# Recurrent scan beside dense layers: state and scan input laid out by batch entry and position

### Which function is being tuned?

```python
def _L1_attn_ref(x, A, Bm, C, D, ln_w, ln_b, W1, b1, W2, b2):
    xB = jnp.einsum('bth,sh->tbs', x, Bm)
    xD = jnp.einsum('bth,oh->tbo', x, D)
    def step(state, inp):
        xb_t, xd_t = inp
        state = jnp.tanh(state @ A.T + xb_t)
        out = state @ C.T + xd_t
        return (state, out)
    final_state, outs = jax.lax.scan(step, state0, (xB, xD))
    out_seq = jnp.transpose(outs, (1, 0, 2))
    y = _layernorm(out_seq + x, ln_w, ln_b)
    h = jax.nn.gelu(jnp.einsum('bth,fh->btf', y, W1) + b1, approximate=False)
    ...

x = x + 0.5 * _L0_ffn_ref(_layernorm(x), ...)   # expert layer
x = x + _L0_attn_ref(_layernorm(x), ...)
x = x + 0.5 * _L0_ffn_ref(_layernorm(x), ...)   # expert layer
x = x + 0.5 * _L1_ffn_ref(_layernorm(x), ...)   # "a"
x = x + _L1_attn_ref(_layernorm(x), ...)        # the recurrence, then "r"
x = x + 0.5 * _L1_ffn_ref(_layernorm(x), ...)   # "z"
```

### What does the change do?

The state tiles and the scan inputs of a group (`nT["p"]`) are laid out as (s, t), batch entry first, in place of (t, s). The copy that fills the scan inputs becomes contiguous, and so do the weight operands of `mix_tiles`. The scan step reads its 4 state columns 128 elements (512 bytes) apart and the tanh writes them so. The scan's PSUM bank keeps the order (t, s): `input_product` reads contiguous columns and writes every fourth column of the bank.

```diff
+        def at_step(tile, t):
+            return tile[:, :].rearrange("p (s t) -> p t s", s=NB)[:, t, :]
...
                     if k == "p":
-                        dve.tensor_copy(nT[k][g % 2][:, :].rearrange("p (t s) -> p s t", s=NB),
-                                        src[:, :].rearrange("p (s t) -> p s t", s=NB)).then_inc(k_nT[k], 1)
+                        dve.tensor_copy(nT[k][g % 2][:, :], src[:, :]).then_inc(k_nT[k], 1)
...
-                    nc.tensor.matmul(scan[g % 2][0:STATE, part], rnnB[:, :], nT["p"][g % 2][:, part], start=(s == 0),
-                                     stop=False, skip_group_check=True)
+                    nc.tensor.matmul(scan[g % 2][0:STATE, :].rearrange("p (t s) -> p s t", s=NB)[:, s, :], rnnB[:, :],
+                                     nT["p"][g % 2][:, part], start=(s == 0), stop=False, skip_group_check=True)
...
                     dst = post_misc[:, s * 128:(s + 1) * 128]
-                    nc.tensor.matmul(dst, state[g % 2][0:STATE, :].rearrange("p (t s) -> p s t", s=NB)[:, s, :],
-                                     rnnC[:, :], start=True, stop=False)
-                    ins = nc.tensor.matmul(dst, nT["p"][g % 2][:, :].rearrange("p (t s) -> p s t", s=NB)[:, s, :],
-                                           rnnD[:, :], start=False, stop=True)
+                    part = slice(128 * s, 128 * (s + 1))
+                    nc.tensor.matmul(dst, state[g % 2][0:STATE, part], rnnC[:, :], start=True, stop=False)
+                    ins = nc.tensor.matmul(dst, nT["p"][g % 2][:, part], rnnD[:, :], start=False, stop=True)
...
-                        last = state[b][:, NB * (t - 1):NB * t] if t else state[1 - b][:, 512 - NB:512]
+                        last = at_step(state[b], t - 1) if t else at_step(state[1 - b], 127)
...
-                        nc.scalar.activation(state[b][0:STATE, NB * t:NB * (t + 1)], scan[b][0:STATE, NB * t:NB * (t + 1)],
+                        nc.scalar.activation(at_step(state[b], t)[0:STATE, :], scan[b][0:STATE, NB * t:NB * (t + 1)],
                                              ACT.Tanh).then_inc(s_tanh, 1)
```

More of the change, by code:

```diff
@@ L1295, in input_product, with mix_tiles @@
                     part = slice(128 * s, 128 * (s + 1))
-                    nc.tensor.matmul(scan[g % 2][0:STATE, part], rnnB[:, :], nT["p"][g % 2][:, part], start=(s == 0),
-                                     stop=False, skip_group_check=True)
-            def mix_tiles(pe, g, part):
-                if part == 0:
+                    nc.tensor.matmul(scan[g % 2][0:STATE, :].rearrange("p (t s) -> p s t", s=NB)[:, s, :], rnnB[:, :],
+                                     nT["p"][g % 2][:, part], start=(s == 0), stop=False, skip_group_check=True)
+            def mix_tiles(pe, g, pair):
+                if pair == 0:
                     pe.wait_ge(s_tanh, ONE + 128 * (g + 1))
@@ L1305, in mix_tiles @@
                     pe.wait_ge(k_h["a"], ONE + FC)
-                for s in (2 * part, 2 * part + 1):
+                for s in (2 * pair, 2 * pair + 1):
                     dst = post_misc[:, s * 128:(s + 1) * 128]
-                    nc.tensor.matmul(dst, state[g % 2][0:STATE, :].rearrange("p (t s) -> p s t", s=NB)[:, s, :],
-                                     rnnC[:, :], start=True, stop=False)
-                    ins = nc.tensor.matmul(dst, nT["p"][g % 2][:, :].rearrange("p (t s) -> p s t", s=NB)[:, s, :],
-                                           rnnD[:, :], start=False, stop=True)
-                if part:
+                    part = slice(128 * s, 128 * (s + 1))
+                    nc.tensor.matmul(dst, state[g % 2][0:STATE, part], rnnC[:, :], start=True, stop=False)
+                    ins = nc.tensor.matmul(dst, nT["p"][g % 2][:, part], rnnD[:, :], start=False, stop=True)
+                if pair:
                     ins.then_inc(s_out, 1)
```

### What does the profiler show before the change?

The page is one execution under the profiler, slowest core; times in us unless marked ns, Lnnn a source line. Parts: engine busy times, 40 slices in busy tenths (PEclk is TensorE's granted clock), DMA queues, the critical chain, the costliest instruction groups (busy, mean ns, idle before and its releaser), DMA issues.

```text
span 2223.6 us, 36427 instructions
## 1 busy us (share of the span) xinstructions
PE 1791.9 (81%) x13416; PEld 1288.1 (58%) x13416; DVE 1011.1 (45%) x3005; ACT 835.0 (38%) x2264; POOL 194.0 (9%) x314
## 2 busy tenths in 40 slices
PE   1889896848858688557887897998989989886866
PEld 1666675447546475545665565666666656655544
DVE  3666754775876778755542322332222222210101
ACT  1434342744546456422433323242232232323221
POOL 1212211001000010011111000010010000000000
PEclk8999997869879799677997557686585685866556
DMA  6000000000000000000000000000000000000000
GB/s 156 1 1 0 1 1 1 1 1 3 2 1 3 2 2 2 1 1 1 1 1 1 1 1 1 1 1 5 1 5 1 1 5 1 6 0 6 5 5 5
DMA packets 12015, 13.07 MB, mean 6 GB/s; under 512 B 1648, under 2 KB 10640, under 8 KB 11280
## 3 DMA queue, kind: packets, MB, share of 16 engines
q1 hardware_dynamic: 11840, 10.77, 1.8%
HBM read 8.67 MB, written 2.10 MB: 5 GB/s over the span
## 4 chain that ended last, share of the span: by engine, by line
issue 51%; POOL 3%; POOLq 2%; PE 0%; DVE 0%; ACT 0%; ACTq 0%; SPq 0%; DVEq 0%
POOL m_pairs L707 1%; POOLq L674 1%; POOL m_root_p L717 0%; POOL m_roots L698 0%; POOL m_root_r L717 0%; POOLq L716 0%; POOL m_root_a L717 0%; POOL m_root_z L717 0%; PE m_post_misc L1285 0%; PE m_up L1274 0%; POOLq L689 0%; POOLq L687 0%; POOL m_roots L691 0%; POOLq L685 0%; POOLq L682 0%
## 5 line engine op out<-in xcount | busy, mean ns | idle before, releaser
L1582 ACT ACTIVATE m_state<-m_scan 32x4 f32<-32x4 f32 x1024 | 166.1, 162 | 695.3 <-PE m_scan L1445 694.7
L1445 PEld LDWEIGHTS m_scan<-m_state,rnnA 128*32 128x32 f32 x2048 | 170.2, 129 | 343.6 <-ACT m_state L1582 192.0
L1445 PE MATMUL m_scan<-m_state,rnnA 128*32 128x4 f32 x2048 | 259.0, 197 | 106.2 <-ACT m_state L1582 106.2
L1222 PE MATMUL m_down<-moe,m_hT 128*128 128x128 f32 x1024 | 229.1, 374 | 3.1 <-DVE x_all L889 3.1
L889 DVE SCALAR_TENSOR_TENSOR x_all<-m_down,m_weight,x_all 128x128 f32<-128x128 f32 x256 | 71.9, 343 | 330.7 <-PE m_down L1222 330.7
L1222 PEld LDWEIGHTS m_down<-moe,m_hT 128*128 128x128 f32 x1024 | 183.7, 259 | 13.3 <-issue 7.4
L1212 PE MATMUL m_up<-m_x2T,moe 128*128 128x256 f32 x384 | 171.5, 554 | 1.6 <-ACT m_hT L1524 1.5
L2225 DVE TENSOR_TENSOR att_big<-at_ring,att_big 128x512 f16<-128x512 f32 x192 | 123.9, 685 | 50.5 <-ACT att_big L1907 49.7
L286 PEld LDWEIGHTS f_down<-moe,f_hT 128*128 128x128 f32 x1024 | 125.3, 194 | 28.0 <-issue 26.7
L1907 ACT ACTIVATE att_big<-at_ring 128x512 f16<-128x512 f32 x192 | 111.2, 596 | 67.8 <-PE at_ring L2040 66.0
L277 PE MATMUL f_up<-f_x2T,moe 128*128 128x512 f32 x256 | 123.9, 608 | 5.8 <-ACT f_hT L193 5.8
(11 more groups left out here) (332 smaller groups left out, 3173.1 us busy)
## 6 DMA issues: line engine op xcount, KB each, us to landing
x_all<-in_x SPq DMA_DIRECT2D x4, 512.0 KB, 6.0
moe<-in_moe SPq DMA_DIRECT2D x2, 1024.0 KB, 6.9
out<-x_all SPq DMA_DIRECT2D x8, 256.0 KB, 2.3
bin<-in_bin SPq DMA_DIRECT2D x2, 256.0 KB, 7.7
mlp<-in_mlp SPq DMA_DIRECT2D x2, 256.0 KB, 6.0
att_big<-in_att_wq SPq DMA_DIRECT2D x1, 512.0 KB, 11.0
att_big<-in_att_wk SPq DMA_DIRECT2D x1, 512.0 KB, 13.0
att_big<-in_att_wv SPq DMA_DIRECT2D x1, 512.0 KB, 14.9
```

The costliest lines, as they stand in the source:

```text
L1222: ins = nc.tensor.matmul(down[:, s * 128:(s + 1) * 128], hT[c % H_RING][:, s * 128:(s + 1) * 128], w2[:, c * 128:(c + 1) * 128], start=(c ...
L1445: nc.tensor.matmul(scan[b][0:STATE, NB * t:NB * (t + 1)], rnnA[:, :], last, start=False, stop=(t == 127), skip_group_check=True).then_inc( ...
L1582: nc.scalar.activation(state[b][0:STATE, NB * t:NB * (t + 1)], scan[b][0:STATE, NB * t:NB * (t + 1)], ACT.Tanh).then_inc(s_tanh, 1)
```

### How fast was the old version?

| what | value |
|---|---|
| device time, median of 3 runs | 2217.57 us (2214.38 to 2232.25) |
| the profiled execution's own time | 2225.43 us |
| its span in the profile | 2223.6 us |
| PE (TensorE products) busy | 1791.9 us, 81%, 13416 instructions |
| PEld (TensorE weight loads) busy | 1288.1 us, 58% |
| DVE (VectorE) busy | 1011.1 us, 45% |
| ACT (ScalarE) busy | 835.0 us, 38% |
| POOL (GpSimd) busy | 194.0 us, 9% |
| first and last scan step in the trace | 1125.0 us and 2177.2 us |

### What was predicted before the run?

It took 1,024 serial scan steps, paced by TensorE's own time or waiting for the tanh, with mixing products exposed between steps. 2217.6 - 20 (weight loads) + 4 (scan steps) + 2 (input product) gave about 2204 us, range 2187 to 2227.

### Faster or slower?

Change in run time: -6.7%.

The changed kernel took 2075.97 us (median of 4 runs, 2070.97 to 2213.28) against 2221.24 us before (2214.38 to 2232.25): ratio 0.9334, 95% interval 0.9278 to 0.939, some 145 us faster. Executions at half clock for far longer than the kernel's others are left out of all ratios here, two of the changed kernel's nine (2213 us) among them, and in the traced one of these two the clock falls inside the mixing products of all of the first six groups with the same contiguous weights, so the change makes such falls rarer and does not rule them out.

What follows compares the result with a forecast made beforehand.

Steps and rivals of the forecast that it cites:

- The place: Mixing products between two scan steps: nothing hides them, they outlast a step's round trip, so every ns lost is the kernel's.
- The direct saving: 128 mixing instructions lose their strided weight load: 0.12 to 0.19 us each, 15 to 24 us in all, taken as 20.
- by products of another layer: Same-width products with contiguous weights, 0.145 to 0.26 us each, against 0.33 to 0.38 us for a strided mixing instruction.
- The strided scan step: Each scan step reads four columns and writes four elements 512 bytes apart: at 4 ns a step, 4 us added.
- The forecast of 2 us for the input product: Input product, 64 instructions writing PSUM with a stride: perhaps 2 us added.
- The sum: Whole kernel: 2217.6 - 20 + 4 + 2, about 2204 us.
- in a slow stretch: Mixing products: two start 0.76 us after the two before, against 0.67; eight contiguous-weight products take 2.08 us, against 1.16.
- The range's lower end, 2187 us: Whole kernel: lower end of the range of 2187 to 2227 us, given 8 times in 10.
- The strongest case for the other side: Scan steps: stride paid in full every step, some 29 ns, 30 us in all, takes back the 20, ends at 2228 us.
- the sign: Products of the mixing products' width with contiguous weights: 1.16 us for eight, or 2.08 us in a slow stretch.

### Why the prediction of 2204 us was wrong

**What held.** The place was right: the mixing products stand between two scan steps, TensorE has nothing to put beside them, and their strided weights cost time. The direct saving was forecast at 20 us (15 to 24); at full clock a mixing instruction takes 0.21 us in place of 0.33, some 2 us less for the 16 of a group, 16 us for eight groups. That this lies in the forecast's range is in part luck: by products of another layer an instruction was to save 0.19 us at full clock and 0.12 at half, and it saves 0.12 and 0.02 (0.36 us in place of 0.38). The strided scan step was put at 4 ns: in the traces the 420 steps with no other product before the next step take 4 ns longer at full clock (median 477 to 481) and 7 at half (520 to 527), some 2.6 us in all, and two kernels that differ in the scan's layout (both with contiguous mixing weights 128 rows high, and no fall of the clock in a mixing stretch) took 2051.3 and 2047.9 us. The forecast of 2 us for the input product, which writes every fourth PSUM column, was too much: eight of its instructions take 1.03 us at full clock either way.

**The step that failed.** The sum took the clock as given: it priced a mixing product at full rate and "in a slow stretch", and left every other product of the stage as it was. But the long slow stretches begin in the mixing products. In the kernel before, the granted clock falls from 2.4 to 1.2 GHz inside the mixing products of all of the first six groups, and the other layers' products then run at half clock for up to 85 us after the fall. From the first mixing products to the sixth, the kernel before needs 720 us with some 490 us at half clock; the changed kernel 590 us with some 190 us. Of the time at half clock, 375 us follow a fall in the mixing products of these five groups in the kernel before, 85 us in the changed one; the rest is nearly the same. These 130 us between the two stretches, of 154 us between the two profiled spans, are the main part of the gain. Some 10 us of them are the direct saving in five groups; the rest is time that products outside the change no longer lose, a term that the sum put at nothing.

**The main cause, and how it was told from others.** The main cause of the gain is that with contiguous weights in the mixing products the granted clock mostly no longer falls to half there, so the products after them run at full clock. With the contiguous weights alone in the kernel before, the time was 2103 us: 115 of the 145 us. With the strided weights put back into the changed kernel it was 2180 us. The stride is not needed for a fall: with all weights contiguous, and products of 4 moving columns added that made the mixing stretch as long as before, the kernel took 2216 us; with products of 128 moving columns in their place, and a stretch of 5.8 us, it took 2080 us. Nor is it the time since the clock's last rise: with the mixing products moved later in the kernel before, the falls moved with them. Before each of these falls TensorE was at mixing products that came slowly or were narrow, without a gap between them; the strided weight loads had slowed them so. Contiguous weights do not rule the fall out: in the changed kernel the clock still fell in the mixing products of the first group, and it no longer did so there when the state weights were made 128 rows high (2047 us).

TensorE's page in the Trainium skill, "TensorE: Matmul & The Clock Gate", section "Why this matters for your kernels", advises against idle gaps between bursts of products so that the clock is not lowered. The trace here shows more than that: in the kernel before, the clock fell while TensorE's busy time was 3.10 of 3.10 us.

**What was left out of the rivals.** The range's lower end, 2187 us, was the direct saving at its largest and no more. The strongest case for the other side priced slower scan steps; no case had the rate of the other products change. Yet the trace of the kernel before showed the sign: eight products of one kind at 2.08 us and, 2 us later, at 1.16, with a mean granted clock of 0.67 in the second half of the span against 0.86 in the first. The question of what went before each fall was not asked.

**What stays open.** With the strided weights put back, the changed kernel is still 38 us faster than the kernel before (2180 against 2218 us), and with contiguous weights alone the kernel before is 27 us slower than the changed one (2103 against 2076). Since the layouts as such differ by 3 us where no mixing product lowers the clock, both are probably differences in when the clock falls and comes back, as the mean clock also says (0.779 to 0.790 with the strided weights put back, 0.77 in the kernel before); what brings it back sooner in one than in the other was not tried. Why the clock falls in the first group of the changed kernel and holds in the next four, with the same products, is open too.

### What carries over to other kernels?

Where the page shows TensorE's granted clock at half in a busy stage, find the instruction at which each fall begins and price the change with the time after the fall, not only with its own microseconds: here 2 us of slow products in a group cost the group some 26 us (130 us over five groups). Weights that are loaded at a stride, weights of changing height and products of few columns are what to look for there; padding the state weights from 32 to 128 rows with zeros, which adds arithmetic and changes no result, took the kernel from 2076 to 2047 us.

### What did the runs show of the hardware?

- TensorE can be busy without a gap, as the profile counts it, and lose its clock: in the kernel before, 5.90 us of mixing products without idle time began at full clock and ended at half, and 41.5 us of products without idle time after them stayed there.
- Pairs of products whose weights are 32 and 128 rows high in turn started 0.42 us apart, pairs with 128 rows throughout 0.22 us (the first 0.32), at the same 128 moving columns and full clock.
- Weights at a stride of 16 bytes: 0.33 us an instruction at full clock, contiguous 0.21; at half clock 0.38 and 0.36. "SBUF — State Buffer" of the Trainium skill, section "Door 1: The DMA port swizzle (why `[64,N]` ≈ `[32,N]`)", says that reads that cross to a new 16-byte line pay a penalty; the full-clock rows agree.
- The same section of the Trainium skill says that a PSUM pattern that is not contiguous slows products a lot. The rows differ: at full clock the input product's eight instructions took 1.03 us writing contiguous columns and 1.03 us writing every fourth.
- ScalarE's tanh of 32 x 4 numbers took 166 ns with its four columns 512 bytes apart and 162 ns side by side; VectorE's copy of 128 x 512 numbers 1061 ns with a strided output and 686 ns without.
